# A two-layer Perceiver block on eight cores: order of the first projections, and cross attention with scores made once

## The edit

Three parts, and small moves beside them.

- Start: all eight first key projections and two values come before the first maximum unit; one value projection goes ahead of the turning of pair 0's maxima, one behind, and the first scores wait for one copy less.
- Pair 1's low queries come by DMA from SBUF (`q_lo`) instead of from DRAM with those of the later pairs.
- Second cross attention: scores are made once, with queries on the partitions, in eight parts of 128 queries x 1024 keys. Each part has its own maximum, and its exponential reads PSUM with the maximum as bias and sums rows. TensorE transposes the part, ScalarE and VectorE copy a half each, and TensorE multiplies it with the context rows. VectorE adds parts with weights that correct for the differing maxima.
- ScalarE's copy of the Fourier product goes ahead of its first copies for the scan.

```diff
@@ -53,9 +53,11 @@
 HEADS_BANK, SUMS_BANK = 1, 0
 SCORE_BANKS, PV_BANK = (4, 5, 6), 7
 LAST_BANKS = (2, 3)
-EARLY_K, EARLY_V, LATE_V = 6, 2, 2
-WARM = 11
-MAX4_BANKS = (6, 7, 0, 1)
+EARLY_V, LATE_V = 2, 2
+WARM = 17
+MAX4_BANKS = (6, 0)
+PARTS4 = S // CK
+CT = CK // P
 QK5_BANKS = (0, 6, 7, 1)
 TURNS = {0: 1, 1: 2, 3: 3, 4: 4, 5: 5}
 LNS = 7
@@ -190,11 +192,11 @@
         cursor[0] = work_at
         qp_hi, qp_lo = place("qp_hi", L, dt=F32R), place("qp_lo", L, dt=F32R)
         qbk = place("qbk", QT)
-        nm4 = place("nm4", L)
-        nm4f = place("nm4f", QT)
-        mx4 = place("mx4", QT, 16)
-        p4 = place("p4", 4, 2 * L)
-        psumP = place("psumP", 2 * L)
+        nm4, mx4, w4, sum4, ws4 = (place(n, QT * PARTS4) for n in ("nm4", "mx4", "w4", "sum4", "ws4"))
+        least4, total4 = place("least4", QT), place("total4", QT)
+        p4 = place("p4", 2, CK)
+        pT4 = place("pT4", CK)
+        o4 = place("o4", QT, P)
         ocT, rs4 = place("ocT", L), place("rs4", QT)
         ends.append(cursor[0])
@@ -516,10 +518,10 @@
             for j in range(2):
                 ones_row(1, j)
             pool.wait_ge(s("q_soft"), 16 * 3)
-            for row in (0, DH):
+            for row, part in ((0, q_hi), (DH, q_hi), (ONE_ROW + 1, q_lo)):
                 for j in range(2):
                     r, dims = HP * j + row, RP + DH * j
-                    pool.dma_start(f32(q_stack[r:r + DH, 1, :]), f32(q_hi[dims:dims + DH, 0, :])
+                    pool.dma_start(f32(q_stack[r:r + DH, 1, :]), f32(part[dims:dims + DH, 0, :])
                                    ).then_inc(s("q_soft"), 16)
             for c in range(NC):
                 pool.wait_ge(s(f"ks_soft{c}"), 16 * 3)
@@ -668,11 +670,11 @@
                     for j in range(2):
                         r = HP * j
                         act.dma_start(f32(q_stack[r:r + 2 * DH, 2:, :]), q_rows[j][:, 2:, :]).then_inc(s("q_in"), 16)
-                        act.dma_start(f32(q_stack[r + ONE_ROW + 1:r + RS, 1:, :]), q_low_rows[j][:, 1:, :]
+                        act.dma_start(f32(q_stack[r + ONE_ROW + 1:r + RS, 2:, :]), q_low_rows[j][:, 2:, :]
                                       ).then_inc(s("q_in"), 16)
+            v_copy(VB - 2)
             max_row(0)
-            for v in range(VB - LATE_V, VB):
-                v_copy(v)
+            v_copy(VB - 1)
             for p in range(NP):
                 for st in range(STEPS):
@@ -720,15 +722,14 @@
             act.wait_ge(s("bc_mm"), 1)
             act.activation(bc_hl, ps[0:4 * NST, 2, 0:L], ACT.Identity, bias=bc_b).then_inc(s("bc_hi_ready"), 1)
             gate_half(1)
+            act.wait_ge(s("uf_mm"), 1)
+            act.activation(uf.rearrange("p r c d -> p (r c d)"), ps[:, 4:6, :].rearrange("p a b -> p (a b)"),
+                           ACT.Copy).then_inc(s("uf_ready"), 1)
             for n in range(NST):
                 act.wait_ge(s("c_ready"), n + 1)
                 if n >= 2:
                     act.wait_ge(s("hc_ready"), KF * (n - 1))
                 act.activation(c_bc[:, n % 2, :], ps[:, 2 + n % 2, 0:L], ACT.Copy).then_inc(s("c_bc_ready"), 1)
-                if n == 1:
-                    act.wait_ge(s("uf_mm"), 1)
-                    act.activation(uf.rearrange("p r c d -> p (r c d)"), ps[:, 4:6, :].rearrange("p a b -> p (a b)"),
-                                   ACT.Copy).then_inc(s("uf_ready"), 1)
             act.wait_ge(s("late_weights"), 1)
             act.activation(m_dft.rearrange("p c d -> p (c d)"), ps[:, 0, :], ACT.Copy).then_inc(s("m_ready"), 1)
@@ -740,9 +741,33 @@
             act.activation(warm, one_col, ACT.Exp)
             act.wait_ge(s("qbk_mm"), QT)
             act.activation(qbk, ps[:, 4, 0:QT], ACT.Identity, bias=b_qk[:, 1:2]).then_inc(s("qbk_ready"), 1)
-            for k in range(UN4):
-                act.wait_ge(s("s4_shifted"), k + 1)
-                act.activation(p4[:, k % 4, :], p4[:, k % 4, :], ACT.Exp).then_inc(s("p4_ready"), 1)
+
+            def exponential4(m):
+                act.wait_ge(s("nm4_ready"), m + 1)
+                if m >= 2:
+                    act.wait_ge(s("p4_turned"), 2 * (m - 1))
+                bank = MAX4_BANKS[m % 2]
+                act.activation(p4[:, m % 2, :], ps[:, bank:bank + 2, :].rearrange("p a b -> p (a b)"), ACT.Exp,
+                               bias=nm4[:, m:m + 1], accum_out=sum4[:, m:m + 1]).then_inc(s("p4_ready"), 1)
+
+            exponential4(0)
+            exponential4(1)
+            for m in range(QT * PARTS4):
+                act.wait_ge(s("p4_turned"), 2 * m + 1)
+                act.activation(pT4[:, 0:PK], ps[:, 2, :], ACT.Copy).then_inc(s("pT4_first"), 1)
+                if m + 2 < QT * PARTS4:
+                    exponential4(m + 2)
+                if m % PARTS4 == PARTS4 - 3:
+                    qt = m // PARTS4
+                    act.wait_ge(s("least4_ready"), qt + 1)
+                    at = slice(qt * PARTS4, (qt + 1) * PARTS4)
+                    act.activation(w4[:, at], nm4[:, at], ACT.Exp, scale=-1.0, bias=least4[:, qt:qt + 1]
+                                   ).then_inc(s("w4_ready"), 1)
+                if m >= QT * PARTS4 - 2:
+                    qt = m - (QT * PARTS4 - 2)
+                    act.wait_ge(s("o4_turned"), qt + 1)
+                    act.activation(ocT[:, qt * P:(qt + 1) * P], ps[:, 6 - 6 * qt, 0:P], ACT.Copy
+                                   ).then_inc(s("ocT_ready"), 1)
             xnT_copy(5)
             def mask_high(heads):
@@ -851,9 +876,10 @@
                         pe.wait_ge(s("ones_row"), 2)
                         pe.wait_ge(s("filled"), 3)
                     if p == 1 and un == 0:
+                        pe.wait_ge(s("q_soft"), 16 * 9)
+                        pe.wait_ge(s("ones_row"), 4)
+                    if p == 2 and un == 0:
                         pe.wait_ge(s("q_in"), 16 * 4)
-                        pe.wait_ge(s("q_soft"), 16 * 7)
-                        pe.wait_ge(s("ones_row"), 4)
                     if un % (2 * QT) == 0:
                         wait_stack(pe, p, c // 2)
                     max_free(pe, p, un)
@@ -964,26 +990,23 @@
                 for c in range(KF):
                     ins = mm(ps[:, 0, m * L:(m + 1) * L], w_q0[:, c, m * P:(m + 1) * P], xnT[:, c, :], c == 0, c == KF - 1)
             ins.then_inc(s("q_ready"), 1)
-            for i in range(2, EARLY_K):
+            for i in range(2, NPC):
                 project_k(i)
+            for v in range(EARLY_V):
+                project_v(v)
             pe.wait_ge(s("q_lo_ready"), 1)
             for un in range(0, UNITS, 2):
                 max_unit(0, un)
                 max_unit(0, un + 1)
-                if un == 0:
-                    for i in range(EARLY_K, NPC):
-                        project_k(i)
-                    for v in range(EARLY_V):
-                        project_v(v)
                 for v in (*values_between(un), *values_between(un + 1)):
                     project_v(v)
             max_unit(1, 0)
             pe.wait_ge(s("ident_ready"), 2)
+            project_v(VB - 2)
             pe.wait_ge(s("v_done"), VB - LATE_V)
             max_turn(0)
-            for v in range(VB - LATE_V, VB):
-                project_v(v)
-            pe.wait_ge(s("v_done"), VB)
+            project_v(VB - 1)
+            pe.wait_ge(s("v_done"), VB - 1)
             for i in range(2):
                 next_scores(0, i, (1, 1 + i))
             pe.wait_ge(s("filled"), 4)
@@ -1102,68 +1125,72 @@
                 passes(ps[:, 4, j:j + 1], [(xnT[:, c, j * P:(j + 1) * P], w_qk[:, c, LAT:LAT + 1]) for c in range(KF)]
                        ).then_inc(s("qbk_mm"), 1)
+            def scores4(m):
+
+                qt, part = m // PARTS4, m % PARTS4
+                if m >= 2:
+                    pe.wait_ge(s("p4_ready"), m - 1)
+                q = slice(qt * P, (qt + 1) * P)
+                for half in range(2):
+                    kk = slice(part * CK + half * PK, part * CK + (half + 1) * PK)
+                    bank = ps[:, MAX4_BANKS[m % 2] + half, :]
+
+                    pe.wait_ge(s("qp_parts"), 2 * qt + 1)
+                    passes(bank, ((qp_hi[:, q], ct_hi[:, kk]), (qp_hi[:, q], ct_lo[:, kk])), stop=False)
+                    pe.wait_ge(s("qp_parts"), 2 * qt + 2)
+                    ins = mm(bank, qp_lo[:, q], ct_hi[:, kk], start=False)
+                ins.then_inc(s("mx4_ready"), 1)
+
+            def turn4(m):
+                pe.wait_ge(s("p4_ready"), m + 1)
+                for half in range(2):
+                    if m >= 1:
+                        pe.wait_ge(s("pT4_first" if half == 0 else "pT4_second"), m)
+                    for t in range(CT // 2):
+                        ins = pe.transpose(ps[:, 2 + half, t * P:(t + 1) * P],
+                                           p4[:, m % 2, half * PK + t * P:half * PK + (t + 1) * P], ident)
+                    ins.then_inc(s("p4_turned"), 1)
+
```

(193 more changed lines are left out.)

## What the kernel has to compute

```python
# x: (2, 256, 256); ctx: (2, 4096, 128); LN is a layer norm without weights
# layer 0: cross attention of 16 heads, a state-space block, a Fourier product
Q = LN(x) @ Wq.T;  K, V = split(ctx @ Wkv.T)             # 16 heads of 16
x = x + (softmax(Q K^T / 4) V) @ Wo.T
x = x + ssm_block(LN(x))                                 # conv, scan over 16 states, gate
x = x + real(ifft(fft(LN(x)) @ w)) + bias
# layer 1: cross attention with one head of 256, top-5 self attention, experts
q = LN(x) @ Wq + bq;  k = ctx @ Wk + bk;  v = ctx @ Wv + bv
x = x + softmax(q k^T) v
x = x + sparse_self_attention(LN(x))                     # 16 heads, 5 queries each
x = x + top2_of_8_experts(LN(x))
```

## The kernel as it stood

| | |
|---|---|
| time, median of 3 runs | 406.68 us (402.63 to 408.18) |
| profiled execution | 398.18 us, span 396.4 us on the slowest core |
| PE busy | 375.2 us (95%) |
| DVE busy | 284.6 us (72%) |
| ACT busy | 211.2 us (53%) |
| chain that ended last | PE 71%, DVE 11%, issue 9%, ACT 3%, DMA 2% |
| granted TensorE clock, slices 1 to 10 of 40, in tenths | 9989969999 |

### Its profile

One profiled execution on the slowest core, in us unless ns is written; L12 is line 12 of the kernel. 1 busy time (PEld: TensorE's weight loads), 2 busy tenths in 40 slices (PEclk: granted clock), 3 DMA queues, 4 the chain that ended last, 5 costly groups with the idle time before them and its releaser, 6 DMA issues.

```text
span 396.4 us, 7606 instructions; the slowest of 8 cores (392.5 to 396.4 us)
## 1 busy us (share of the span) xinstructions
PE 375.2 (95%) x2938; PEld 234.6 (59%) x2938; DVE 284.6 (72%) x399; ACT 211.2 (53%) x414; POOL 114.0 (29%) x156
## 2 busy tenths in 40 slices
PE   7798799999999999999999989989998999999996
PEld 5465555444555555555544764448888989873553
DVE  6568689866999999999802579976688866823331
ACT  2343568877999998989898441111205418112210
POOL 7769840267395000000000017751000007100000
PEclk9989969999999999999999999999999999999999
DMA  7758813377734799871000799004900000291000
GB/s 180 202 155 189 256 43 81 67 152 260 186 82 108 187 255 237 207 210 41 0 2 2 231 340 324 8 1 116 307 3 2 0 2 0 84 291 52 1 2 7
DMA packets 15748, 48.28 MB, mean 122 GB/s; under 512 B 3536, under 2 KB 7648, under 8 KB 14560
## 3 DMA queue, kind: packets, MB, share of 16 engines
q1 hardware_dynamic: 12128, 41.69, 37.9%
q10 hardware_dynamic: 2208, 3.64, 3.4%
q0 software_dynamic: 1376, 2.48, 2.8%
HBM read 37.33 MB, written 7.14 MB: 112 GB/s over the span
## 4 chain that ended last, share of the span: by engine, by line
PE 71%; DVE 11%; issue 9%; ACT 3%; DMA 2%; POOL 1%; SPq 1%; ACTq 0%; POOLq 0%; DVEq 0%
PE ps L798 69%; DVE mxp L1360 3%; DVE h_st L1445 3%; DVE ps L1439 2%; ACT probs L687 2%; DMA w_q<-in_wq_rows 2%; PE ps L1281 1%; DMA q_stack<-q_lo 1%; POOL rstd L474 1%; DVE stats L1335 1%; ACT v_all L643 0%; PE ps L814 0%; SPq L423 0%; ACT xnT L611 0%; POOL qm_lo L598 0%
## 5 line engine op out<-in xcount | busy, mean ns | idle before, releaser
L1360 DVE TENSOR_REDUCE mxp<-ps 128x2 f32<-128x1024 f32 x128 | 154.3, 1224 | 19.4 <-PE ps L798 18.4
L687 ACT ACTIVATE probs<-ps 128x512 f32<-128x512 f32 x256 | 136.4, 602 | 15.6 <-PE ps L798 6.4
L798 PEld LDWEIGHTS ps<-q_stack,k_stack 49*128 49x128 f32 x512 | 61.2, 188 | 56.8 <-ACT probs L687 47.2
L798 PE MATMUL ps<-q_stack,k_stack 49*128 49x256 f32 x512 | 92.7, 312 | 1.9 <-ACT probs L687 1.1
L798 PE MATMUL ps<-k_stack,q_stack 49*128 49x512 f32 x256 | 90.1, 459 | 4.2 <-DVE mxp L1360 2.2
L798 PE MATMUL ps<-probs,v_all 128*17 128x256 f32 x1024 | 81.3, 390 | 0.3 <-ACT probs L687 0.2
L798 PEld LDWEIGHTS ps<-k_stack,q_stack 49*128 49x128 f32 x256 | 44.0, 187 | 10.7 <-issue 5.5
L474 POOL TENSOR_TENSOR rstd<-mv,minus_half 128x2 f32<-128x2 f32 x6 | 4.4, 726 | 158.4 <-DVE mv L1338 158.4
L798 PEld LDWEIGHTS ps<-probs,v_all 128*17 128x17 f32 x1024 | 17.1, 95 | 18.3 <-issue 0.7
L586 POOL TENSOR_TENSOR hc<-h_st,c_bc 128x256 f32<-128x256 f32 x31 | 21.9, 723 | 17.1 <-DVE h_st L1445 10.7
L798 PE MATMUL ps<-hc,ident 128*128 128x256 f32 x64 | 21.3, 426 | 2.0 <-POOL hc L586 1.2
(11 more groups left out here) (270 smaller groups left out, 575.5 us busy)
## 6 DMA issues: line engine op xcount, KB each, us to landing
w<-in_w SPq DMA_DIRECT2D x8, 2048.0 KB, 16.4
k_stack<-k_parts SPq DMA_DIRECT2D x48, 128.0 KB, 3.3
k_stack<-k_parts SPq DMA_DIRECT2D x48, 64.0 KB, 3.6
k_parts<-k_hi SPq DMA_DIRECT2D x4, 512.0 KB, 3.9
k_parts<-k_lo SPq DMA_DIRECT2D x4, 512.0 KB, 5.3
w_all<-in_packed SPq DMA_DIRECT2D x2, 1006.0 KB, 8.3
ct_raw<-in_ctxT SPq DMA_DIRECT2D x3, 512.0 KB, 9.0
k_stack<-k_hi POOLq DMA_DIRECT2D x24, 64.0 KB, 4.7
```

Of the source, the lines that this page charges most:

```text
L687: act.activation(probs[:, g % PRING, :], ps[:, score_bank(p, st, j), :], ACT.Exp, scale=SCALE).then_inc(s("p_ready"), 1)
L798: return pe.matmul(out, lhsT, rhs, start=start, stop=stop, skip_group_check=True)
L1360: dve.tensor_reduce(mxp[:, p % 2, :, qt, c:c + 1], ps[:, bank:bank + 2, :], AX.X, ALU.max).then_inc(s("mx_used"), 1)
```

## Measured

Over 20 runs each, the median fell from 406.43 us (399.82 to 411.54) to 400.54 us (391.53 to 403.20), 1.4%. The profiled execution fell from 398.18 to 391.86 us, 6.3 us. These three numbers differ for the most part because a single core whose TensorE clock falls decides the slowest-core time. Of the changed kernel's 20 runs, twelve took 400.4 to 403.2 us, and the slowest clock in each was a core's mean of 0.958 to 0.965.

A forecast was written before the change was run, and what follows sets the result against it. From about 62 us the chain of waits was taken as nearly all TensorE, so savings at the start reach the end. 406.7 - 2.3 - 1.2 - 2.0 = 401.2 us, range 396.5 to 405.5.

The forecast's parts named there:

- The start: From pair 0's maxima to the first scores: 2.3 us saved by earlier maxima and 1.2 us on the way to the scores.
- the order of keys, values and maxima: First projections: keys and values wedged between maximum units go first, so the maxima end near 40.8, not 43.1 us: 2.3 us.
- the hand-over to the first scores: Maximum to first scores, 4.1 us: one value projection, its copy's wait and the low queries' wait go, saving 1.2 us.
- the 0.69 us pauses: Among pair 0's sixteen maxima on VectorE: an idle gap of 0.69 us that returns every four units.
- The low queries: Before the first scores: the wait for the low queries goes, counted within 1.2 us saved there.
- The second cross attention: 282.4 to 322.7 us: 13.9 us removed with the second making of scores, 11.5 added; net 2.4 us less, counted as 2.
- The moved copy: ScalarE's copy of the Fourier product, moved: worth nothing, as VectorE sets that stage.
- The feared loss: Second cross attention: a dependent chain holds TensorE 1 us in each of eight parts, eats both gains, ends at 409 us.
- Missing the low clock near 55 us: TensorE's clock near 55 us: avoiding its low level could give 2 us more, outside the sum.
- the predicted 5.5 us: Whole kernel: the savings of 2.3, 1.2 and 2.0 us taken from 406.7 us to reach 401.2 us.

## Afterwards

### Why the prediction was right on the work and short on the time

The main cause of the faster kernel is 4 to 5 us of work and waiting taken off the path of every core, the larger part at the start and 1.8 us in the second cross attention. With everything changed but the place of one ScalarE copy, cores with a mean granted clock of 0.99 or more took 388.8 us (median) where the kernel before took 393.9 us on the same chip, and cores at 0.998 or more 388.8 against 393.1 us. With the start alone changed, cores at 0.99 or more took 391.2 instead of 394.4 us, and with the second cross attention alone 392.6 instead of 394.4 us; 3.2 + 1.8 = 5.0. At 0.998 or more the start gave 2.5 us, and 2.5 + 1.8 = 4.3. The compared time fell by 10.2 us, a ratio of 0.9749 (0.9707 to 0.9792). About half of that is not work removed.

- **The start, predicted 3.5 us (2.3 for the order of keys, values and maxima, 1.2 for the hand-over to the first scores): somewhat high.** It gave 3.2 us, and 2.5 us on cores at 0.998 or more. Moving the keys and two values ahead of the maxima, with a longer warm-up, gave 2.1 us by itself (1.4 us at 0.998 or more). TensorE did this work while it waited for the query stack, and the sixteen maxima then ran with the 0.69 us pauses alone: on a core at full clock they took 20.6 instead of 23.0 us. The 2.3 us had been read from a core at a low clock, on which they took 24.7 us. The hand-over and the low queries together gave 1.1 us (0.4 + 0.7); the 0.4 us is within the noise.
- **The low queries, counted inside that 1.2 us: right only beside the order.** Sent from SBUF in the old order they gave nothing (394.6 against 394.4 us): TensorE then waited 0.3 to 0.6 us for pair 1's keys, less than the 0.8 to 1.8 us before, and why that difference was lost is not shown. In the new order, which reaches pair 1 sooner, they saved 0.7 us (391.9 to 391.2 us), as waits of 0.5 to 1.1 us for them went.
- **The second cross attention, predicted 2.0 us: right.** It gave 1.8 us alone. From the Fourier product ahead of it to the first projections behind it every core took 51.4 us before and 49.6 us after, 1.4 us less up to its result and 0.4 us behind it on the slowest cores. Making the scores a second time had cost 11 us of TensorE; transposes, narrower products and 2.8 us of waits at both ends take back most of it. The 64 transposes have a mean duration of 273 ns in the profile, but eight of them take 0.87 us of the chain, 0.11 us each, and it is that distance that is paid. The Trainium skill, "TensorE: Matmul & The Clock Gate", Part 4: PE-mode transpose, gives about 275 ns for a 128 x 128 bf16 transpose in a kernel's context; the duration here agrees for float32, and as a price per transpose it would be more than twice too high.
- **The moved copy, predicted nothing: right.** Without it the change still gave 5.1 us.
- **The feared loss, 1 us per part in a chain of maximum, exponential, transpose and copy, did not come.** From the first transpose at 282.9 us to 304 us TensorE was busy without a gap; scores made two parts ahead cover the chain. Only the last two parts, with no scores left to make, wait.
- **The step that failed is the last: "Missing the low clock near 55 us could give 2 us more", the only place that the clock had in the sum, and a sum taken from one core onto the slowest of eight.** Its size was wrong. Of the 10.2 us, 5.2 us are beyond the work removed. Four profiled cores, of other kernels of this case, had TensorE at its lower level of 1.2 GHz from about 47 to 50 us until 71 to 74 us, and ended 6.6 to 10.4 us over the median of their kernel. Over all runs, cores with a mean clock below 0.97 took 403.8 us (median; three cores) before and 399.4 us after the change, against 394.4 and 389.3 us for cores at 0.99 or more. The change does not keep such cores away: on the chip where both were run, 24 of 88 cores of the kernel before and 14 of 56 of the changed kernel (but for the moved copy) were below 0.97. Whether a run has one moves its time by more than the whole change. Twelve of the changed kernel's 20 runs had one, and all took over 400 us; the eight others took 391.5 to 396.3 us. Of the 20 runs of the kernel before only two took less than 402 us.
- **A smaller effect of the clock does come with the new start.** In the profiled executions 15 of 24 cores with the old order had TensorE at half clock for a few us before 30 us (in the kernel before on four cores, such as core 0 with 0.94 from 3 to 30 us), and none of 32 with the new order in the experiments. The longer warm-up came with the new order, so the traces can't say which of the two does it. It fits the 0.7 us between 3.2 and 2.5 us above.
- **What is left of the 10.2 us.** The cores became more alike: the long stretch of heads began within 58.4 to 61.9 us before and within 56.3 to 57.8 us after, so a slowest core gains more than a typical one. The profiled executions show it, 398.2 us before and 391.9 us after, 6.3 us. The remaining 3.9 us I put down to which runs the ratio compares: it weighs the changed kernel's runs near 392 us, of which none had a core at a long low clock, against runs of before above 400 us. On the two chips where the cores of before are known, every run of it above 403.5 us had a core at 0.966 or less. For the 20 runs that the ratio comes from this is argued and not shown, as their clocks by core are not known for the kernel before. The fastest of the 20 runs of each, 399.8 and 391.5 us, are 8.3 us apart. The medians over all 20 runs, 406.4 and 400.5 us, are 5.9 us apart. That this is close to the predicted 5.5 us is luck in part: on another chip the change without its moved copy had a median over all runs of 408.5 us against 406.0 us before.

Open is what makes the clock of one core fall near 50 us and spare the next with the same instructions. It fell there in kernels with the old order and with the new, and with the new cross attention beside the old order. No run here was made to settle it.

### What to carry to other kernels

Work that a pass must have anyway belongs in the wait ahead of it, not between its first units: price both by the idle time on either side. Removing one wait pays only as far as the next transfer behind it, so the low queries paid only once the order made them last. When the metric is the slowest of eight cores, read the span and clock of each core before a ratio is explained: sum the work on cores at full clock, measure a stage between two landmarks that every core has, and forecast the chance that one of them loses clock as a term of its own.

### What the runs showed of the hardware

- TensorE's granted clock fell to half while it was busy all the time: 0.50 from 50 to 70 us with 10.00 of 10 us busy, after a stretch with 8.19 of 10 us busy in which no single gap was longer than 0.81 us (one core of the kernel with only the keys and two values moved ahead). At each place only some cores of a run did so: 9 to 24 us, 47 to 74 us and 230 to 252 us.
- The profiled execution of the changed kernel shows another picture, which no other kept trace does. All eight cores read 0.81 from 18 to 22 us with TensorE busy for 4.00 of 4 us; cores 0 to 3 kept to 0.81 until 30 us and cores 4 to 7 were back at 1.00 from 24 us:

```profile
18.00:30.00 12.00, 11.12 (x44) 6.74 (x43) 9.21 (x10) 3.99 (x7) 11.61 (x13) 0.81 0.76 181
```

  In rows of 2 us the value is 0.81 each time, so this is not half and full clock in turn. These cores still ended at 388.6 to 390.1 us.
- Depth and length set the price. A core at 0.50 from 50 to 70 us lost 8.6 us (400.4 against a median of 391.8 us); one at 0.50 to 0.57 from 231 to 241 us lost 2.4 us (391.2 against 388.8 us).
- The read of the low queries from DRAM took 7.8 to 8.6 us to land on four cores before the change (37.79 to 45.94 us on core 0), and TensorE stood idle on them for 1.1 to 1.8 us for it.
